# Stage one of an adaLN transformer block in eight slots per iteration, with score maxima from the high parts

### What is the reference?

```python
mod = (silu(c) @ wmod).reshape(16, 6, 1, 256)       # sa, ca, ga, sb, cb, gb
ga, gb = sign * maximum(abs(.), 0.25)
h = layernorm(x) * (1 + ca) + sa
q, k, v = split_heads(h @ w_qkv.T + b_qkv)
probs = softmax(q @ k.T / 4)
x = x + ga * ((probs @ v) @ w_o.T + b_o)
h = layernorm(x) * (1 + cb) + sb
p = top_p_weights(softmax(h @ router_w.T), 0.9)      # [tokens, 8]
out = sum(p[:, e] * (silu(h @ gate_w[e].T) * (h @ up_w[e].T)) @ down_w[e].T for e in range(8))
x = x + gb * out
```

### What does the change do?

Stage one is written anew as an iteration q of eight slots. Each slot takes, on TensorE, one pair of transposed scores (batch q-1 or q-2), one pair of scores for maxima (batch q or q-1), one gated piece (batch q-3 or q-4), and one or two of the other products. Maxima have banks 0 and 1, exponentials 2 and 3, all gated pieces bank 5, one buffer each; both down products share bank 6 with q and v. The scores for the maxima now use the high parts of q and k alone, straight from SBUF: 32 rows, of which a mask keeps one head's 16. ScalarE writes the first expert's share to `acc`, and the clearing of `acc` goes. The transpose of `at` and its high and low parts are done in halves, the low part of the second norm moves to GpSimd. A batch now spans one iteration more, and stage one runs through iteration B+3 rather than B+1. The loads at the start are reordered.

```diff
-            def early_bank(c, i): ... 4 if i in (1, 3, 5) else 5
+        def piece_of(c, slot):
+            return (c.at(-3), slot - 2) if slot >= 2 else (c.at(-4), slot + 6)
+        def exp_pair(c, slot):
+            return (c.at(-1), slot - 4) if slot >= 4 else (c.at(-2), slot + 4)
+        def max_pair(c, slot):
+            return (c, slot - 3) if slot >= 3 else (c.at(-1), slot + 5)
+            def scores(c, slot):
+                b, pair = max_pair(c, slot)
+                if b.real:
+                    if pair == 0:
+                        wait(pe, s["qe_ready"], 2 * (b.n + 1))
+                        wait(pe, s["kh_ready"], b.n + 1)
+                    wait(pe, s["max_done"], PAIRS * b.n + pair)
...
+                            rows = slice(VW * (2 * half + i), VW * (2 * half + i + 1))
+                            mm = pe.matmul(bank[:, i, t * S:(t + 1) * S],
+                                           qe[rows, b.par, odd, k, t * P:(t + 1) * P], kh[rows, b.par, k, :],
+                                           start=True, stop=True, tile_position=(VW * (2 * half + i), 0))
...
+                scores_transposed(q, 2)
+                scores(q, 2)
+                weighted_values(b2, 2)
+                router()
+                gate_up_piece(q, 2)
+
+                maxima_transposed()
+                scores_transposed(q, 3)
+                scores(q, 3)
+                gate_up_piece(q, 3)
+                second_down(0)
+
+                scores_transposed(q, 4)
+                scores(q, 4)
+                weighted_values(b2, 3)
+                gate_up_piece(q, 4)
+                second_down(1)
+
+                scores_transposed(q, 5)
+                scores(q, 5)
+                gate_up_piece(q, 5)
+                v()
+                output_projection()
...
+            def iteration(q):           # VectorE, slot 2 to 5
+                maxima(q, 2)
...
+                gated_piece(q, 2)
+                if b1.real:
+                    wait(dve, s["nmt_done"], b1.n + 1)
...
+                    dve.tensor_scalar(nm[:, :], bank[0:H, 7, 0:S], -1.0 / MAXK, None, ALU.mult).then_inc(s["nm_ready"], 1)
+                maxima(q, 3)
+                turned_back(b2, q, 0)
+                gated_piece(q, 3)
...
+                turned_back(b2, q, 1)
+                maxima(q, 5)
+                second_share(b4)
+                route(route_probabilities)
+                gated_piece(q, 5)
...
+                def v():
+                    if q.real:
+                        if b4.real:
+                            wait(pe, s["acc_ready"], TT * (b4.n + 1))
+                        wait(pe, s["q32_ready"], 2 * (q.n + 1))
```

More of the change, by code:

```diff
@@ L58 @@
 STAGED = 2 * KD * I + IJ * D
+ROUTE = 512 - TT * E
 class Batch:
@@ L244, in passes, with first_time, early_bank, run_stage_one @@
             return ((w_hi, a_hi), (w_hi, a_lo), (w_lo, a_hi))
[L246 to L260, removed]
+        def first_time(batch, n):
+            return isinstance(batch.n, int) and batch.n == n
+        def piece_of(c, slot):
+            return (c.at(-3), slot - 2) if slot >= 2 else (c.at(-4), slot + 6)
+        def early_bank(c, slot):
+            return 0 if isinstance(c.n, int) and c.n > B and slot % 2 else 5
+        def exp_pair(c, slot):
+            return (c.at(-1), slot - 4) if slot >= 4 else (c.at(-2), slot + 4)
+        def max_pair(c, slot):
+            return (c, slot - 3) if slot >= 3 else (c.at(-1), slot + 5)
+        def run_stage_one(engine, iteration):
+            for n in range(-1, 6):
                 iteration(Batch(n // 2, n % 2))
-            with engine.Fori(2, (B - 2) // 2) as half:
+            with engine.Fori(3, (B - 2) // 2) as half:
                 iteration(Batch(half, 0))
                 iteration(Batch(half, 1))
-            for n in range(B - 2, B + 2):
-                if n in between:
-                    between[n]()
+            for n in range(B - 2, B + 4):
                 iteration(Batch(n // 2, n % 2))
@@ new lines, in iteration @@
+            def iteration(q):
+                b1, b2, ahead = q.at(-1), q.at(-2), q.at(2)
+                if ahead.real and not (isinstance(ahead.n, int) and ahead.n < 2):
+                    load_x(ahead)
+                if b2.real:
+                    wait(sp, s["gated_ready"], b2.n)
+                    sp.dma_start(ga_bc[:, :], gates_d[0, bass.ds(b2.n, 1), :].rearrange("a d -> (a d)").partition_broadcast(P)).then_inc(s["ga_in"], 16)
+                if b1.real:
+                    wait(sp, x1_out[b1.par], 16 * b1.half)
+                    wait(sp, s["xn2_ready"], TT * b1.n - TT)
+                    sp.dma_start(xr[:, b1.par, :, :],
+                                 x[bass.ds(b1.n, 1)].rearrange("a (t p) d -> p (a t) d", p=P)).then_inc(xr_in[b1.par], 16)
+                if q.real:
+                    if q.par == 0:
+                        wait(sp, stack_in[q.par], 12 * 16 * q.half)
+                    wait(sp, s["qh_ready"], q.n + 1)
+                    wait(sp, s["ql_ready"], q.n + 1)
+                    if q.par == 1:
+                        wait(sp, stack_in[q.par], 12 * 16 * q.half)
+                    for part, src in enumerate((qh, ql)):
+                        sp.dma_start(q_d[q.par, part].rearrange("(k p) s -> p k s", p=P), src[:, :, :]).then_inc(s["scr_written"], 16)
+                if b1.real:
+                    wait(sp, s["nm_ready"], b1.n + 1)
+                    for odd in range(2):
+                        sp.dma_start(qst[64 * odd + STACK:64 * odd + STACK + 1, b1.par, :, :],
+                                     nm[PAIRS * odd:PAIRS * (odd + 1), :]).then_inc(nm_in[b1.par], 16)
+                if q.real:
+                    wait(sp, s["kh_ready"], q.n + 1)
+                    wait(sp, s["kl_ready"], q.n + 1)
+                    for part, src in enumerate((kh[:, q.par, :, :], kl[:, :, :])):
+                        sp.dma_start(k_d[q.par, part].rearrange("(k p) s -> p k s", p=P), src).then_inc(s["scr_written"], 16)
+                    wait(sp, s["consts_ready"], 3)
+                    wait(sp, s["scr_written"], 64 * (q.n + 1))
+                    wait(sp, s["scT_done"], PAIRS * q.n - PAIRS)
@@ L364, in iteration @@
                             for stack, scratch, part in ((qst, q_d, qpart), (kst, k_d, kpart)):
[L365 to L377, removed]
+                                src = scratch[q.par, part].rearrange("(s o d) t -> o d s t", o=2, d=HD)[odd]
+                                sp.dma_start(stack[row:row + HD, q.par, :, :], src).then_inc(stack_in[q.par], 16)
+                if first_time(q, 0):
+                    load_permuted()
+                if first_time(q, 1):
+                    store_gates()
+                    wait(sp, s["gates_out"], 16)
+                    load_next(1)
+                if first_time(q, B - 2):
+                    load_next(2)
+                if b2.real:
+                    wait(sp, s["x1_ready"], b2.n + 1)
+                    sp.dma_start(x1_d[bass.ds(b2.n, 1)].rearrange("a (t p) d -> p (a t) d", p=P),
+                                 xr[:, b2.par, :, :]).then_inc(x1_out[b2.par], 16)
             def load_next(e):
@@ L453, in inverse_deviation, with divided @@
                 pool.tensor_tensor(nb[:, :], mv[:, :, 0], rs[:, :], ALU.mult).then_inc(nb_sem, 1)
[L455 to L459, removed]
+            def divided(b, half):
+                if b.real:
+                    wait(pool, s["rec_ready"], KD * b.n + half + 1)
+                    wait(pool, s["aT_ready"], KD * b.n + half - 1)
                     groups = slice(2 * half, 2 * half + 2)
@@ L462, in divided, with attention_low, hidden_low @@
                                        rec[:, groups, :].unsqueeze(3).to_broadcast([P, 2, QB, HD]), ALU.mult).then_inc(s["at_ready"], 1)
-            def hidden_low(a, i):
+            def attention_low(b, half):
+                if b.real:
+                    wait(pool, s["ah_ready"], KD * b.n + half + 1)
+                    pool.tensor_tensor(al[:, half, :], aT[:, half, :], ah[:, half, :], ALU.subtract).then_inc(s["al_ready"], 1)
+            def hidden_low(c, slot):
+                a, i = piece_of(c, slot)
                 if a.real:
@@ new lines, in iteration @@
+            def iteration(q):
+                ahead, b2, b3 = q.at(1), q.at(-2), q.at(-3)
+                hidden_low(q, 0)
+                divided(b2, 0)
+                if b3.real:
+                    wait(pool, s["h2h_ready"], b3.n + 1)
+                    pool.tensor_tensor(h2l[:, :, bass.ds(S * b3.n, S)], h2T[:, :, :], h2h[:, :, bass.ds(S * b3.n, S)],
+                                       ALU.subtract).then_inc(s["h2l_ready"], 1)
+                if q.real:
+                    wait(pool, s["qh_ready"], q.n + 1)
+                    pool.tensor_tensor(ql[:, :, :], q32[:, :, :], qh[:, :, :], ALU.subtract).then_inc(s["ql_ready"], 1)
+                hidden_low(q, 1)
+                if ahead.real:
```

(275 more changed lines are left out.)

732 lines of the change are left out of this document (287 added, 445 removed).

### What does the profiler show before the change?

One profiled execution on the slowest core, in us unless ns is written; L12 is line 12 of the kernel. 1 busy time (PEld: TensorE's weight loads), 2 busy tenths in 40 slices (PEclk: granted clock), 3 DMA queues, 4 the chain that ended last, 5 costly groups with the idle time before them and its releaser, 6 DMA issues.

```text
span 1390.8 us, 28541 instructions
## 1 busy us (share of the span) xinstructions
PE 1304.6 (94%) x10124; PEld 834.3 (60%) x10124; DVE 942.8 (68%) x1811; ACT 617.1 (44%) x1133; POOL 307.3 (22%) x389
## 2 busy tenths in 40 slices
PE   5779999999999999889999999999999999999997
PEld 3336666666666666565566656556566656665555
DVE  4467777777777777766666666766666676666677
ACT  4466666666666666443233323332333333333321
POOL 4244444444444444340000000000000000000332
PEclk9579999999999999999999999999999999999999
DMA  6322222222222232001000100100010002000233
GB/s 195 103 66 66 66 66 67 64 64 64 64 64 64 64 96 71 13 9 46 1 0 0 45 0 0 45 0 0 0 45 0 0 0 90 0 0 1 76 90 91
DMA packets 81519, 62.57 MB, mean 45 GB/s; under 512 B 7072, under 2 KB 75584, under 8 KB 81472
## 3 DMA queue, kind: packets, MB, share of 16 engines
q1 hardware_dynamic: 81472, 61.95, 16.6%
HBM read 44.99 MB, written 16.81 MB: 44 GB/s over the span
## 4 chain that ended last, share of the span: by engine, by line
PE 77%; issue 8%; ACT 5%; DVE 5%; POOL 3%; DMA 1%; SPq 1%; ACTq 0%; DVEq 0%; POOLq 0%
PE bank L1106 72%; PE bank L1212 3%; ACT prob L592 2%; PE bank L1174 2%; POOL hl L478 1%; DVE mx L915 1%; ACT xn L549 1%; PE bank L1193 1%; DVE sg_e L884 1%; DVE tq L925 1%; ACT th_e L572 1%; DVE hf_e L889 0%; POOL at L461 0%; POOL proj L498 0%; POOL rs L451 0%
## 5 line engine op out<-in xcount | busy, mean ns | idle before, releaser
L1106 PE MATMUL bank<-h2h,gu_h 128*128 (+2 forms) x1280 | 431.4, 337 | 2.8 <-issue 1.0
L1106 PE MATMUL bank<-h2h,gu_l 128*128 (+2 forms) x1280 | 430.6, 336 | 0.0
L1106 PE MATMUL bank<-h2l,gu_h 128*128 (+2 forms) x1280 | 430.6, 336 | 0.0
L1106 PE MATMUL bank<-dn_h,qst 128*128 128x256 f16 x768 | 209.4, 273 | 0.9 <-issue 0.9
L1106 PE MATMUL bank<-dn_h,kst 128*128 128x256 f16 x768 | 209.4, 273 | 0.0
L1106 PE MATMUL bank<-dn_l,qst 128*128 128x256 f16 x768 | 209.4, 273 | 0.0
L1037 DVE SCALAR_TENSOR_TENSOR prob<-prob,bank 128x512 f32<-128x512 f32 x192 | 131.4, 684 | 113.7 <-ACT prob L724 113.5
L724 ACT ACTIVATE prob<-bank 128x512 f32<-128x512 f32 x192 | 113.5, 591 | 196.0 <-PE bank L1106 195.6
L1106 PEld LDWEIGHTS bank<-h2h,gu_h 128*128 128x128 f16 x1280 | 125.0, 98 | 101.8 <-issue 20.2
L1106 PEld LDWEIGHTS bank<-h2h,gu_l 128*128 128x128 f16 x1280 | 125.2, 98 | 96.4
L522 POOL TENSOR_TENSOR vx<-acc,at 128x512 f32<-128x512 f32 x14 | 17.9, 1302 | 718.7 <-DVE acc L1028 718.7
(11 more groups left out here) (141 smaller groups left out, 2007.2 us busy)
## 6 DMA issues: line engine op xcount, KB each, us to landing
qst<-q_scratch SPq DMA_DIRECT2D x96, 64.0 KB, 2.9
kst<-k_scratch SPq DMA_DIRECT2D x96, 64.0 KB, 3.1
xa<-in_x SPq DMA_DIRECT2D x16, 256.0 KB, 3.9
staged<-in_gate_t SPq DMA_DIRECT2D x8, 512.0 KB, 3.9
staged<-in_up_t SPq DMA_DIRECT2D x8, 512.0 KB, 5.1
staged<-in_down_t SPq DMA_DIRECT2D x8, 512.0 KB, 5.7
xr<-in_x SPq DMA_DIRECT2D x16, 256.0 KB, 2.7
residual<-xr SPq DMA_DIRECT2D x16, 256.0 KB, 3.1
```

The source lines that it names most:

```text
L1106: mm = pe.matmul(dst, w, a, start=(i == 0), stop=(i == len(terms) - 1))
```

### What were the times without the change?

| what | value |
|---|---|
| time, median of three | 1390.42 us |
| profiled execution, its own time | 1392.47 us |
| its span in the profile | 1390.8 us |
| mean granted TensorE clock | 0.981 |
| busy: PE, DVE, ACT, POOL | 1304.6, 942.8, 617.1, 307.3 us |
| first and last of the 16 writes of `nm` (line 968, one per iteration) | 48.7 and 572.3 us, median 0.41 us |
| one maxima reduction (L915), one exponential (L592) | 1215 and 1023 ns |
| one gated product (L884 or L889), one tanh (L572) | about 0.42 us, about 0.4 us |
| one pair's scores to the next matmul; twelve 256-column matmuls | 0.33 us; 1.31 us |
| both halves of `early_share` (L900) | 0.88 us |
| clock in 30 to 60, 60 to 90, 90 to 120 us | 0.62, 0.67, 0.91 |

### What happened to the run time?

The kernel now needs 2.3% more time.

The changed kernel takes 1421.13 us, median of four runs (1418.43 to 1425.53), against 1390.11 us before (median of four, run beside it): a ratio of 1.0228, 95% interval 1.0201 to 1.0256. The profiled execution took 1419.09 us, its span 1417.4 us, the mean granted clock 0.975 (0.981 before). It is slower by 31 us.

The account below looks back on a forecast made before the run. TensorE was taken to bound stage one. From 1390.4 us, 8 us less over twelve full iterations, 8 less at the start and 4 more for the deeper pipeline gave 1378; the forecast was 1377 us, between 1352 and 1402.

Parts of the forecast that it names:

- the list of new waits: TensorE in slots 3, 4 and 5: new waits of 0.7, about 0.4 and about 0.8 us, 1.9 us per iteration.
- TensorE's own work stays the same: Stage one: matmuls stay the same in number and length, so the change can only win back idle time, about 2.6 us per iteration.
- The four waits of before: TensorE's waits for transposed weighted values, low part of first norm, maxima and some exponentials, 21.1 us in 300, all go.
- Slot 3: Its gated piece follows slot 2's on one bank: tanh and two products 1.5 us, less 0.9 us of matmuls, 0.7 idle.
- Slot 5: The v product waits for the second expert's share, which comes 0.9 us behind the maxima: about 0.8 us.
- The `nm` transfer: `nm`, written after slot 3's gated products, moves by a 1.8 us transfer, leaving about 0.4 us of waiting before slot 4.
- The start: At the kernel's start, scores no longer wait for the `kst` transfers at 30 to 33 us, worth about 8 us.
- the deeper pipeline: One more iteration of pipeline, at a low clock of 0.67, gives some 4 us back; the tail stays about even.
- The other side: In-order VectorE and ScalarE with single-buffered banks chain each slot: idle 3.6 us per iteration, about 1400 us; slower, chance 0.26.

Follow-up runs that it names:

- both waits removed: The changed kernel with the router's logits in bank 6 and the second expert's share added to `acc` before the maxima of slot 5: 1391.52 us, ratio to before 1.0018.

### Why was the prediction wrong?

I forecast 1377 us, faster; the kernel takes 1421 us, slower by 31 us.

**Main cause.** In every full iteration TensorE waits 1.6 to 1.9 us in slot 2, in front of the router, for ScalarE to copy k out of the PSUM bank (one of the eight that TensorE's products are written to) in which the change put the router's logits. ScalarE reaches that copy late, behind a wait for the gated product of slot 1 (0.9 us) and the 1.0 us exponentials of slot 2. The wait is 14.0 us in 300. It costs more than it lasts: the router's matmuls come slowly behind it, and the next gated piece starts 2.4 us later than without it. With the router's logits in the bank of q, which is copied a slot earlier, the kernel took 1396.5 us: 24.6 of the 31 us. With the bank left as it is, and only k copied ahead of the exponentials, the wait fell to 7.0 us in 300 and the time to 1408.3 us.

**The step that failed** is the list of new waits. It counted the gated piece of slot 3, the `nm` transfer in front of slot 4, and v in slot 5, 1.9 us per iteration. I followed the reuse of the banks of the gated pieces and of v, but not of bank 7, where k, the router, the transposed maxima, the output projection and both norm transposes follow one another, although the change gave the router a wait for `k32_ready`, the signal that k is copied, which it did not have before. From that came 34.2 us per iteration; it is 37.4 us.

**A second step failed with it:** that TensorE's own work stays the same and only its idle time can change. In the eleven full iterations it idles 36.3 us instead of 27.2, and it is busy for 375.1 us instead of 360.6 with as many matmuls (3762 and 3764). So of the 23.5 us lost there, 9 are idle time and 14.5 are busy time. Three iterations at full clock show a part of it: 98.5 us busy before, 101.5 after, 100.0 with both waits removed. The router's spread matmuls are the difference of the last two, 0.5 us per iteration. The other 0.5 us per iteration stays with both waits gone; its cause is open. The rest came with the lower clock: three of the iterations ran at 0.94, and were busy for 106.7 us.

**The terms one by one.**
- The four waits of before would go: right, none is left among TensorE's waits.
- Slot 3, 0.7 us in front of the gated piece: right, 0.6 us by the trace (1.5 less 0.9 us, from which it was worked out, is 0.6 too).
- Slot 5, 0.8 us in front of v: right in size, 0.69 us as idle, and v starts 0.86 us later than without the wait. But its worth was smaller. With the expert's share added ahead of the maxima the wait went, and the kernel took 5.0 us less on top of the router's bank, where twelve iterations of 0.86 us would be 10 us; the output projection then waits for the low part of the attention instead (2.8 us in 300). Without the router's edit it took 4.2 us less, but at a lower clock, so that this number can't price the wait.
- The `nm` transfer, 0.4 us in front of slot 4: wrong, TensorE has no such wait in the steady part.
- The start, 8 us from scores without the DRAM round trip: nearly right for the first maxima (27.4 instead of 34.0 us), but the first `nm` is written only 2.6 us earlier, at 46.1 us. What the start gained, the deeper pipeline took back at the end of stage one: -12.4 and +15.6 us, together 3 us worse, where I had 4 us better. These stretches were not taken apart by a run.
- The other side, 3.6 us idle per iteration and 1400 us: the direction and the idle time (3.3 us) were nearly right, but put down to chains of gated pieces, which are 6.5 of 27.3 us of waiting. It fell 21 us short all the same, since it too left the busy time as it was.

**What the rest of the loss is.** With both waits removed the kernel takes 1391.5 us, the same as before within 2 us. The new form of the scores, 32 rows instead of 48, shows no cost of its own: a pair takes 0.32 us to the next instruction, as before. It gains nothing in the full iterations either (35.2 us at full clock with both waits removed, 35.3 us before). About 4 of the 26.6 us between the profiled executions are the clock: between 340 and 440 us it was granted at 0.93 of full speed, and three iterations there took 38.8 us where their neighbours took 37.4 us (3 x 1.4). It may be more in the medians, for the changed kernel's four executions stand in the order of their mean clock: 1418.4 us at 0.976, 1419.1 at 0.975, 1423.2 at 0.972, 1425.5 at 0.968. So some of the 24.6 us that the router's bank gave back are clock, too. Why the clock fell is open. It does not go with the sum of the waits: with the share first TensorE waited less (21.6 against 27.3 us in 300), and the clock over the full iterations was lower, 0.96 against 0.98. It goes rather with the router's wait: 0.99 with the wait halved, 1.00 with it gone, with or without the other edit. The mean clock of one and the same kernel differs by as much from run to run (0.968 to 0.976), so that this is not shown.

### What carries over to other kernels?

When products are put in a new order, list for each PSUM bank everything that passes through it in one iteration, and for each occupant the engine that empties it and what stands ahead of that on this in-order engine. A small product (here 12 matmuls of 8 columns) in the wrong bank holds up all that follows it on TensorE. Try another bank for it before touching the schedule: here that gave 24.6 us, in a rewrite that otherwise came out even. Price a wait by what the next instruction would wait for anyway: 0.86 us removed in front of v was worth 0.4 us per iteration. And compare busy time with the number of instructions as well as idle time, or a loss that sits in slower matmuls goes unseen.

### What did the runs show of the hardware?

A wait cost more than its length. The router's twelve matmuls started within 0.83 us after a wait of 1.6 us and within 0.29 us without one. The length of the wait made no difference to that: with k copied earlier it was 0.69 and 1.01 us in two iterations, and the matmuls behind it started within 0.86 and 0.83 us. The weight loads (PEld) of the changed kernel in that stretch:

```profile
317.39 0.35 PEld L1271 LDWEIGHTS bank<-prob,vx 128*32 128x32 f32 x8
319.82 0.10 PEld L1188 LDWEIGHTS bank<-wr_h,h2h 128*128 x1 [2.08 <-issue]
...
320.63 0.10 PEld L1188 LDWEIGHTS bank<-wr_h,h2l 128*128 x1
```

No weights were loaded in the 2.08 us of waiting; in the program the wait stands ahead of the first load, too. They came afterwards one by one, each with its matmul. That the loads set the pace is not shown: with the router in the other bank they also came one by one with their matmuls, only faster. The Trainium skill, "TensorE: Matmul & The Clock Gate", section "Step-by-step: what each phase is for", says that the queue pulls a weight load ahead of matmuls in flight. The trace shows no such load while TensorE waited on the semaphore.

The clock can be lower for a while in the middle of a stage in which TensorE is 91% busy: a mean of 0.93 from 340 to 440 us in the changed kernel, with 1.00 on either side of it, which means that part of the time was spent at 1.2 GHz instead of 2.4 GHz. The same page, section "HAM oscillation — how this bites in real kernels", says that waits between groups of matmuls, there for DMA, can bring the clock down. Here the waits are for other engines, and none between 200 and 500 us is over 1.9 us. The clock was lower in the kernels with the router's wait, but the one with less waiting in all had the lower clock (0.96 against 0.98), so the traces show the fall and not its cause.
